# MoE router weights brought to the feature rows by SBUF-to-SBUF DMAs in place of a spreading product

### What does this kernel compute?

```python
def _L2_ffn_ref(x, Wr, Wg, Wu, Wd, Sg, Su, Sd):
    E, K, F, FS = 16, 2, 64, 128
    xf = x.reshape(T, d)
    shared = jax.nn.silu(xf @ Sg) * (xf @ Su) @ Sd
    probs = jax.nn.softmax(xf @ Wr, axis=-1)
    topk_p, topk_i = jax.lax.top_k(probs, K)
    cw = jnp.zeros((T, n_exp), x.dtype).at[jnp.arange(T)[:, None], topk_i].add(topk_p)
    def step(acc, ew):
        wg, wu, wd, c = ew
        y = jax.nn.silu(xf @ wg) * (xf @ wu) @ wd
        return (acc + y * c[:, None], None)
    routed, _ = jax.lax.scan(step, jnp.zeros_like(xf), (Wg, Wu, Wd, cw.T))
    return (routed + shared).reshape(b, s, d)
```

### What was edited?

The fp32 weights are no longer split: VectorE hands them on as they are, TensorE turns them in fp32, and ScalarE evicts them to `w_top_t`, one partition for each expert and a half for each token group. SyncE then issues two DMAs for each routed chunk, each of which copies one 2 KB row of `w_top_t` to 64 partitions of one of four slots of WB (128 KB written by each, 48 in all). GpSimd waits for both before it multiplies. The spreading product, its selector constant and its eviction are gone, and so are the waits that MK's shared use made. The turn of the second group's weights stands before the gate and up products of its first chunk, where it stood behind them.

```diff
-        SEL = [sb(f"sel{m.m}", [3 * m.E, m.routed, P], BF16) for m in moes]
-        W3 = sb("w_split", [P, GT, 48], BF16)
-        WTs = sb("w_split_t", [48, GT * P], BF16)
+        WTs = sb("w_top_t", [16, 2, GT * P])
-        WB = lay(9, [2, GT * P])
+        WB = sb("w_by_row", [P, WB_SLOTS, GT * P])
...
+            def spread_weights(m):                                  # SyncE
+                for gq in range(2):
+                    sp.wait_ge(S["wt_evac"], C + 2 * m.m + gq + 1)
+                    for c in range(m.routed):
+                        r = m.r0 + gq * m.routed + c
+                        sp.wait_ge(S["h_ready"], C + r + 1 - WB_SLOTS)
+                        for e in range(2):
+                            sp.dma_start(WB[64 * e:64 * e + 64, r % WB_SLOTS, :],
+                                         WTs[2 * c + e:2 * c + e + 1, gq, :].unsqueeze(1).to_broadcast([1, 64, GT * P])).then_inc(
+                                wb_landed[r % WB_SLOTS], 16)
...
-                        pool.wait_ge(S["wb_evac"], C + r + 1)        # GpSimd
+                        pool.wait_ge(wb_landed[r % WB_SLOTS], 32 * (r // WB_SLOTS + 1))
...
                 def wt(gq):                                         # ScalarE
-                    act.wait_ge(S["w3t_done"], C + 2 * m.m + gq + 1)
-                    if gq == 1:
-                        act.wait_ge(S["wb_done"], C + m.r0 + m.routed)
-                    mkb = MK[:, :].bitcast(BF16)
-                    s.activation(WTs[0:3 * m.E, :], mkb[0:3 * m.E, 0:GT * P], ACT.Copy).then_inc(S["wt_evac"], 1)
+                    act.wait_ge(S["wt_done"], C + 2 * m.m + gq + 1)
+                    s.activation(WTs[0:m.E, gq, :], MK[0:m.E, :], ACT.Copy).then_inc(S["wt_evac"], 1)
-                def wb(q):
...
-                    s.activation(WB[:, r % 2, :], MK[:, :], ACT.Copy).then_inc(S["wb_evac"], 1)
...
-                    steps.mark(v.tensor_tensor(w32[:, :, 0:E], pp[:, :, 0:E], RR[:, :, 0:E], ALU.subtract))
-                    steps.settle()
-                    dve.wait_ge(S["w3t_done"], C + n)
-                    steps.mark(v.tensor_copy(W3[:, :, 0:E], w32[:, :, 0:E]))
...
-                    v.tensor_copy(W3[:, :, 2 * E:3 * E], wr2[:, :, 0:E]).then_inc(S["w3_ready"], 1)
+                    dve.wait_ge(S["wt_done"], C + n)                 # VectorE
+                    v.tensor_tensor(w32[:, :, 0:E], pp[:, :, 0:E], RR[:, :, 0:E], ALU.subtract).then_inc(S["w_ready"], 1)
...
                 def weights_t(gq):                                  # TensorE
-                    pe.wait_ge(S["w3_ready"], C + G0 + gq + 1)
-                    if gq == 1:
-                        pe.wait_ge(S["wb_evac"], C + m.r(m.chunks - 2) + 1)
-                    mkb = MK[:, :].bitcast(BF16)
+                    pe.wait_ge(S["w_ready"], C + G0 + gq + 1)
                     for t in range(GT):
-                        last = tr(mkb[0:3 * E, t * P:(t + 1) * P], W3[:, t, 0:3 * E], identb[:, :])
-                    last.then_inc(S["w3t_done"], 1)
+                        last = tr(MK[0:E, t * P:(t + 1) * P], w32[:, t, 0:E], ident[:, :])
+                    last.then_inc(S["wt_done"], 1)
-                def spread(q):
...
-                    mm(MK[:, :], SEL[m.m][:, c, :], WTs[0:3 * E, :], start=True, stop=True).then_inc(S["wb_done"], 1)
...
                     for q in range(2 * m.chunks):                   # TensorE's order
                         if q == m.r1:
                             xt_group(1)
+                        if q == m.chunks:
+                            weights_t(1)
                         if m.m == 1 or q >= 2:
                             gate_up(q)
                         if q == m.r1:
                             router(1)
-                        if q == 1:
-                            if m.m == 1:
-                                weights_t(0)
-                            spread(0)
-                        if q == m.chunks:
-                            weights_t(1)
-                        if q >= 1:
-                            spread(q)
+                        if q == 1 and m.m == 1:
+                            weights_t(0)
                         if q >= 2:
                             down(q - 2)
```

More of the change, by code:

```diff
@@ L24 @@
 HB = 4
+WB_SLOTS = 4
 NEG = -1e30
@@ L229, in build @@
         w32 = sb("w_top", [P, GT, 16])
-        wr1 = sb("w_rest1", [P, GT, 16])
-        wr2 = sb("w_rest2", [P, GT, 16])
-        W3 = sb("w_split", [P, GT, 48], BF16)
-        WTs = sb("w_split_t", [48, GT * P], BF16)
+        WTs = sb("w_top_t", [16, 2, GT * P])
         HS = lay(7, [2, GT * P])
         HU = lay(8, [2, GT * P])
-        WB = lay(9, [2, GT * P])
+        WB = sb("w_by_row", [P, WB_SLOTS, GT * P])
         H = lay(10, [2, GT * P])
@@ L349, in build @@
         out_stored = sem("out_stored")
+        wb_landed = [sem(f"wb_landed{i}") for i in range(WB_SLOTS)]
         consts = sem("consts")
@@ L358, in build @@
         names = {
-            "vector": "f_abs_ready lstm_xn_ready weights_ready tern_sum q_max scale_ready xq_ready q_done_v nm_ready cc_ready hve_ready x_ints_ready h_evac conv_done h_step_ready xn_ready fa_ready max_ready qz_ready o_normed moe_xn_ready router_shifted w3_ready hu_ready shared_ready".split(),
+            "vector": "f_abs_ready lstm_xn_ready weights_ready tern_sum q_max scale_ready xq_ready q_done_v nm_ready cc_ready hve_ready x_ints_ready h_evac conv_done h_step_ready xn_ready fa_ready max_ready qz_ready o_normed moe_xn_ready router_shifted w_ready hu_ready shared_ready".split(),
             "tensor": "ob_done taps_done tern_t_done o_down tern_total q_spread up_gate_done gates_done tok_done arg_done qk_done pvl_done backl_done xit_done db_done h_done ht_done hit_done last_done xt_done q_done s_done qx_done skq_done pv_done back_done ot_done y_done mxt_done router_done "
-                      "w3t_done gu_done wb_done down_done".split(),
-            "scalar": "vl_ready h_ints_ready sig_done ctk_ready tern_t_evac bank_evac first_rounded sig_ready f_ln_ready tok_evac dd_ready ol_evac xit_evac db_evac y0_ready hsi_ready h_scaled hit_evac xt_evac q_evac qn_evac exp_done or_evac ot_evac mxt_evac router_exp wt_evac silu_done "
-                      "wb_evac".split(),
+                      "wt_done gu_done down_done".split(),
+            "scalar": "vl_ready h_ints_ready sig_done ctk_ready tern_t_evac bank_evac first_rounded sig_ready f_ln_ready tok_evac dd_ready ol_evac xit_evac db_evac y0_ready hsi_ready h_scaled hit_evac xt_evac q_evac qn_evac exp_done or_evac ot_evac mxt_evac router_exp wt_evac silu_done".split(),
             "gpsimd": "dw_ready v_ready km_ready kl_ready xb_ready upq_ready qm_ready hrs_ready dg_ready h_ready".split(),
@@ L425, in _ @@
                 sp.dma_start(WT[:, 2, j, :], A[f"L3_xattn_W_{n}"]).then_inc(dma["att3"], 16)
+            def spread_weights(m):
[8 more added lines that the diff above has]
+                                wb_landed[r % WB_SLOTS], 16)
+            for m in moes:
+                spread_weights(m)
             for a, b in ((0, 4), (4, 7), (7, 8)):
@@ L474, in _ @@
                 rstd_group(0, gq)
-            def moe_constants(m):
-                steps.mark(g.memset(SEL[m.m][:, :, :], 0.0))
-                for piece in range(3):
-                    steps.settle()
[L481 to L485, removed]
             def late_constants():
@@ L501, in late_constants @@
                                 pattern=[[0, 4], [1, P]], channel_multiplier=-1).then_inc(consts, 1)
-                moe_constants(moes[1])
             def keys_by_head(a, T, off=0):
@@ L565, in attention @@
                 tiles(pool, body, steps, 6, lead=2)
-                if a == 0:
-                    moe_constants(moes[0])
                 rstd_of(ATT[a] + 1, Tile(6))
@@ L576, in moe @@
                         pool.wait_ge(S["hu_ready"], C + r + 1)
-                        pool.wait_ge(S["wb_evac"], C + r + 1)
+                        pool.wait_ge(wb_landed[r % WB_SLOTS], 32 * (r // WB_SLOTS + 1))
                         pool.wait_ge(S["down_done"], C + Q - 1)
-                        g.tensor_tensor(H[:, Q % 2, :], HU[:, r % 2, :], WB[:, r % 2, :], ALU.mult).then_inc(S["h_ready"], 1)
+                        g.tensor_tensor(H[:, Q % 2, :], HU[:, r % 2, :], WB[:, r % WB_SLOTS, :], ALU.mult).then_inc(S["h_ready"], 1)
                     if q == m.chunks + 2:
@@ L849, in run @@
                             router_exp(1)
-                        if q == 1:
-                            if m.m == 1:
-                                wt(0)
-                            wb(0)
-                        if q >= 1:
-                            wb(q)
+                        if q == 1 and m.m == 1:
+                            wt(0)
                         if q == m.chunks - 1:
@@ L884, in quantised @@
                     evac_bank(j)
-                act.wait_ge(consts, 9)
+                act.wait_ge(consts, 8)
```

(16 more changed lines are left out.)

### What does the profiler show before the change?

One profiled execution on the slowest core, in us unless ns is written; L12 is line 12 of the kernel. 1 busy time (PEld: TensorE's weight loads), 2 busy tenths in 40 slices (PEclk: granted clock), 3 DMA queues, 4 the chain that ended last, 5 costly groups with the idle time before them and its releaser, 6 DMA issues.

```text
span 472.9 us, 8751 instructions
## 1 busy us (share of the span) xinstructions
PE 400.0 (85%) x2778; PEld 236.6 (50%) x2778; DVE 308.5 (65%) x839; ACT 219.1 (46%) x464; POOL 189.9 (40%) x366
## 2 busy tenths in 40 slices
PE   6799987899899966945979886689999899978965
PEld 5355544555555445335978333435555545536343
DVE  4478865367788846489654667654254598876853
ACT  2255544444355441683304854244343345544676
POOL 3435634338256528025021255533336555624000
PEclk9599999799999999985989957578999999998965
DMA  6850000000000000000000000000000000000001
GB/s 173 210 117 2 1 1 2 0 1 2 0 1 2 1 3 1 0 0 0 1 1 1 1 2 0 1 0 2 0 1 1 2 0 1 2 1 1 1 1 46
DMA packets 16792, 6.94 MB, mean 15 GB/s; under 512 B 8025, under 2 KB 16622, under 8 KB 16750
## 3 DMA queue, kind: packets, MB, share of 16 engines
q1 hardware_dynamic: 16750, 6.41, 5.4%
HBM read 5.88 MB, written 0.52 MB: 14 GB/s over the span
## 4 chain that ended last, share of the span: by engine, by line
PE 51%; DVE 13%; issue 8%; ACT 6%; POOL 3%; POOLq 0%; DVEq 0%; ACTq 0%
PE bank_skq L1860 7%; PE bank_nat L2015 5%; PE bank_nat L2016 5%; PE bank_nat L1836 4%; PE bank L1877 3%; PE bank L2089 3%; PE bank_skq L2039 3%; PE bank L2039 3%; PE bank_skq L2028 1%; POOL h_rstd L620 1%; PE bank L1900 1%; PE bank L1848 1%; DVE arena L1255 1%; PE bank_nat L2130 1%; DVE chunk_max L1219 1%
## 5 line engine op out<-in xcount | busy, mean ns | idle before, releaser
L741 ACT ACTIVATE arena<-bank_skq 128x1024 f32<-128x1024 f32 x48 | 49.2, 1025 | 64.6 <-PE bank_skq L1860 64.6
L1521 DVE TENSOR_REDUCE q_tok_max<-bank_nat 128x8 f32<-128x1024 f32 x48 | 56.4, 1215 | 8.5 <-PE bank_nat L1836 8.5
L1860 PE MATMUL bank_skq<-arena 64*128 64x512 f32 x192 | 54.2, 641 | 2.3 <-DVE arena L1537 1.5
L579 POOL TENSOR_TENSOR arena<-arena 128x512 f32<-128x512 f32 x24 | 32.2, 1345 | 48.8 <-DVE arena L1664 27.7
L1664 DVE TENSOR_TENSOR arena<-arena,bank_nat 128x512 f32<-128x512 f32 x24 | 16.5, 688 | 44.8 <-ACT arena L829 41.6
L829 ACT ACTIVATE arena<-bank_nat 128x512 f32<-128x512 f32 x28 | 16.7, 596 | 45.2 <-PE bank_nat L2016 45.2
L457 POOL TENSOR_TENSOR var_eps<-mean_var,eps_col 128x1 f32<-128x1 f32 x32 | 6.2, 192 | 73.7 <-DVE mean_var L1064 54.9
L2015 PE MATMUL bank_nat<-xn_group_feat,w_gate 128*128 128x512 f32 x56 | 33.6, 685 | 0.0
L2016 PE MATMUL bank_nat<-xn_group_feat,w_up 128*128 128x512 f32 x56 | 31.1, 638 | 0.0
L1836 PE MATMUL bank_nat<-arena,q_feat 32*128 32x512 f32 x192 | 28.3, 660 | 2.2 <-issue 1.5
L511 POOL TENSOR_TENSOR arena<-k_feat,headmask 128x512 f32<-128x512 f32 x24 | 25.1, 1044 | 11.1 <-PE bank_nat L1836 9.1
(11 more groups left out here) (347 smaller groups left out, 940.6 us busy)
## 6 DMA issues: line engine op xcount, KB each, us to landing
x_res<-in_x_dram SPq DMA_DIRECT2D x2, 256.0 KB, 3.1
ctx_tok<-in_ctx_dram SPq DMA_DIRECT2D x2, 256.0 KB, 3.4
t_nat<-in_L_ffn_w_dram SPq DMA_DIRECT2D x2, 256.0 KB
w_gate<-in_L_ffn_Wg_dram SPq DMA_DIRECT2D x1, 512.0 KB, 4.3
w_up<-in_L_ffn_Wu_dram SPq DMA_DIRECT2D x1, 512.0 KB, 5.1
w_down<-in_L_ffn_Wd_dram SPq DMA_DIRECT2D x1, 512.0 KB, 4.5
w_gate<-in_L_ffn_w_gate_dram SPq DMA_DIRECT2D x1, 256.0 KB, 3.4
w_up<-in_L_ffn_w_up_dram SPq DMA_DIRECT2D x1, 256.0 KB, 3.6
```

Of the source, the lines that this page charges most:

```text
L579: g.tensor_tensor(H[:, Q % 2, :], HU[:, r % 2, :], WB[:, r % 2, :], ALU.mult).then_inc(S["h_ready"], 1)
L741: s.activation(flat(PTs[:, k, r]), SKQ[:, :], ACT.Exp, scale=ATT_SCALE).then_inc(S["exp_done"], 1)
L1521: last = v.tensor_reduce(top, sc, AX.X, ALU.max)
L1860: mm(B[4 + i][:, :], KL[rows, k, r], QZ[rows, r].rearrange("p j q -> p (j q)"), start=True, stop=True).then_inc(S["skq_done"], 1)
```

### How fast was the old version?

| | |
|---|---|
| time, median of 3 (lowest to highest) | 476.96 us (475.05 to 477.69) |
| profiled execution: time, span | 474.69 us, 472.9 us |
| mean granted clock of TensorE | 0.893 of full speed |
| busy: TensorE, VectorE, ScalarE, GpSimd | 400.0, 308.5, 219.1, 189.9 us |
| share of TensorE in the chain that ended last | 51% |
| MoE 0, from its first spreading product to its last down product | 80.67 to 123.19 us |
| MoE 1, the same | 312.37 to 375.41 us |
| DMA packets and bytes in the whole span | 16792, 6.94 MB |

### Faster or slower?

Run time went up by 23.8%.

The kernel takes 590.43 us (588.23 to 591.92, 4 runs) against 477.12 us for the one before, timed beside it: ratio 1.238, 95% interval 1.233 to 1.244. It is 113 us slower.

A forecast was written before the change was run, and what follows sets the result against it. Copies from a single source row were to bound both MoE stages at T near 10 us a chunk: 24T - 96 = +144 us on 477, say 620 us, range 555 to 710.

The forecast's parts named there:

- What bounds the stages: Both MoE stages: bound by TensorE's chain before the change, by copies from a single source row after it.
- pace T: Both MoE stages: time for one routed chunk's two weight copies, 256 KB together.
- the sum: MoE 0 ends at 84.9 + 8T, not 123.2; MoE 1 at 317.7 + 16T, not 375.4; together +144 us.
- the landing of 2.1: Each MoE stage: 2.1 us for landing, within 5.4 us with multiply (1.29) and last two down groups (1.98).
- The size of T: Routed chunks of both MoE stages: T near 10 us, against at most 3.8 us that a chunk takes before.
- How T was reached: Weight copies: 13 GB/s, one engine in single file, gives 20 us; about half that because packets are larger.
- The page's rule: Weight copies: about 27 GB/s per DMA port, four neighbouring partitions on one; T 9.6 us, kernel 611 us.
- The removal: TensorE's chain: 24 spreading products at 0.32 us, 7.7 us, plus some 2 us around the turns of the weights.
- The evictions on ScalarE: Evictions of the spreading products in both MoE stages: claimed to be off the path.
- The rival: Weight copies: many engines read one row at full rate, copies hide behind TensorE, kernel 467 us; faster given 0.15.

### Why was the prediction right, and which of its terms were not?

**The main cause.** The change made the kernel 113 us slower (477.1 to 590.4 us) because every copy reads one SBUF row 64 times, and rows of the same four partitions give 27.2 GB/s between them (25 to 28 in the runs): 128 KB in 4.81 us, two copies in 9.6 us for a chunk that TensorE does in 2.6. With the same copies reading 64 different rows the kernel took 455.4 us, 21 us less than the one before; so reading a single row costs about 135 us, and the issues, the bytes and the rows written nothing that shows. With each copy reading partitions 0 to 3 it took 636.1 us, and with partitions 0, 4, 8 and 12 it took 461.0 us: it is the group of neighbouring rows that sets the pace, not the single row.

**What bounds the stages: right.** The prediction took TensorE's chain for the bound before and the supply of the weights for the bound after, gave the end of each stage as a start plus the number of routed chunks times a pace T, and came to 620 us in a range of 555 to 710. The form of the sum holds, and so does what it named as the bound, the single source row of a copy. It gave MoE 0 as 84.9 + 8T and MoE 1 as 317.7 + 16T on the clock of the kernel before. The last down products ended at 159.65 us and, less the 36.3 us by which MoE 1 began late, at 454.6 us; so T, as the sum has it, was 9.3 us in MoE 0 and 8.6 us in MoE 1. GpSimd's multiplies, which wait for the copies, came 8.9 and 8.4 us apart on average. The rest is the first chunk of each stage, which took a full 9.8 us beside the landing of 2.1, and two small terms of the sum that were off: the copies of MoE 0 began 1.4 us later (80.97 in place of 79.56 us), and the last down products took 3.09 and 2.89 us in place of 1.98, at a granted clock of 0.64 and 0.68 in place of the full one.

**The size of T: too large.** It was put at 10 us. That is 8 x 0.66 + 16 x 1.44, 28 us too much, and 144 less 28 is the 116 us by which the profiled span grew (472.9 to 589.0 us). Two copies from neighbouring rows do take 9.6 us, as the run with the same two rows for every chunk showed (605.4 us, multiplies 9.6 us apart on average). But the change's rows move on by two a chunk, and after every second chunk the new copies read from the next four partitions, which have a path of their own, and overlap with the last of the old ones: behind such moves two chunks came 7.6 and 5.5 us apart. With a chunk's two rows on separate paths a chunk took 4.9 us and the kernel 512.7 us.

**How T was reached: the reason failed, though its value was near.** The prediction took a sixteenth of the best load rate, 13 GB/s, as one engine in single file, and halved the time for the larger packets. Neither step is what happens. All 16 engines together were 86% busy in the first 70 us of MoE 1's copies and moved 31 GB/s, so they were held up, not few; and with each copy reading four rows, 16 times each, a DMA share of 0.23 to 0.26 gave 25 GB/s from partitions 0 to 3 and 98 from 0, 4, 8 and 12. The limit lies in the rows read. That the halved figure came near 9.6 us is luck.

**The page's rule.** The Trainium skill, "SBUF — State Buffer", Door 1, puts partitions 0 to 3 (and 32 to 35) on one DMA port of about 27 GB/s, and partitions 4, 8, 12 and 64 on others. The runs agree: 27.2 GB/s from one row, 25 from rows 0 to 3, 98 from rows 0, 4, 8 and 12, where the stage asked for no more, and 52 from rows 0 and 64 together. They show it for a port that is read; no run here tests whether partitions 32 to 35 share it. The estimate from it, 9.6 us a chunk and 611 us in all, fits the run in which all copies read rows 0 and 1: 9.6 us and 605.4 us.

**The removal: too small.** The spreading products were priced at 0.32 us each, 7.7 us, with 2 more around the turns. With no copies at all the kernel took 461.2 us and with the copies reading 64 rows 455.4, against 476.0: 15 and 21 us. A chunk of MoE 1 fell from 3.13 to 2.61 us from start to start. The missing 0.20 us lies in the neighbours: the eight fp32 down products behind the bf16 product took 0.99 us in place of 0.89, and the two up products ahead of it 0.95 in place of 0.86. If every routed chunk saves as much, 24 x 0.52 is 12.5 us; what the kernels gained beyond that is not broken down. The evictions on ScalarE were put off the path altogether. In the kernel before one of them was on it, the first of MoE 1 (L837), for which TensorE's second spreading product waited 0.78 us:

```profile
312.80 0.60 ACT L837 ACTIVATE arena<-bank_skq 128x512 f32<-128x512 f32 x1 [0.48 <-PE bank_skq L2028]
...
313.54 0.47 PE L2028 MATMUL bank_skq<-w_split_t,sel 48*128 48x512 bf16 x1 [0.78 <-ACT arena L837]
```

In the measured kernel none of this counts, since the copies set both stages.

**The rival.** That many engines can read one row at full rate, for 467 us, fell: the rate was 27 to 35 GB/s in both stages, while the first loads of the same profile reached 219.

### What carries over to other kernels?

Price a DMA whose source is a broadcast SBUF row by the bytes that leave the row, not by the bytes over all engines: here 128 KB at 27.2 GB/s, 4.8 us. Rows of the same four partitions share this rate, while four rows at a spacing of four gave at least 98 GB/s. If a row must go to many partitions, spread the reads first (more source rows, on different groups of four partitions), or leave it to the engine that has the time. And where the DMA engines are 80 to 90% busy at an eighth of the rate that they reach elsewhere in the same profile, look at what they read or write, not at the number of copies.

### What had not been expected

- SyncE's issue shows the pace of the queue: the first copies were issued in about half a microsecond each, the third took 1.91 us, and those from the fourth on mostly 4.77 us, the time of a copy (some took less). With a chunk's two rows on separate paths, where a copy goes through every 2.4 us, an issue took 2.29 us at the median. Here SyncE had nothing else to do.
- One bf16 spreading product between fp32 products cost 0.52 us in the chunk and not its own 0.32: 0.10 us came on the products behind it and 0.09 us on those ahead (start to start, at the full granted clock). Whether its type is the reason was not tested.
- Copies of a single queue overlap: with rows 0 and 64 in turn, 52 GB/s against 28 with rows 0 and 1.
